# Runge-Kutta stages completed in PSUM, and two layer norms reordered

## What was changed

In the recurrence a stage's state is no longer put together by VectorE. The linear term (in units of the stage's step over 64) is written by VectorE straight into the `score` bank, ahead of TensorE, which adds drive, coupling and, by a float32 product with the negative unit matrix, the cubic term. The bank then holds the stage's state in its own unit. In stages 1 to 3 of a step ScalarE takes both tanhs and a square from PSUM, and VectorE forms `cub` from the square. The last stage's state is clipped by VectorE into `q_group` and goes on from there. Two to four unread matmuls at seven of the 16 stages are left out, and a few slots of filling work move. In the first layer norm ScalarE normalises half of the tiles, and the first projections start on high parts; in the second, VectorE normalises two tiles, its other work there is reordered, the first three hidden blocks start on high parts alone, and 15 unread matmuls become 8.

```diff
...
-        UNREAD_AT = {0: 2, 1: 4, 2: 4, 12: 2, 13: 2, 14: 2, 15: 2}
-        EXPAND_AT, GELU_AT, HIGH_AT = (7, 9), (8, 12), (10, 13)
+        EARLY_FILL = {5: 2, 6: 2, 9: 2, 10: 2, 11: 2}
+        EXPAND_AT, GELU_AT, HIGH_AT = (6, 7), (9, 13), (10, 14)
...
+            own.step(nc.gpsimd.memset(neg_eye[:], 0.0))
+            own.wait()
+            nc.gpsimd.affine_select(out=neg_eye[:], in_=neg_eye[:], compare_op=ALU.not_equal, fill=-1.0, base=0,
+                                    pattern=[[-1, P]], channel_multiplier=1).then_inc(eye_ready, 1)
...
+            act.wait_ge(tok_shift_ready, 1)
+            for g in range(G // 2, G):
+                nc.scalar.activation(x_norm[:, g], x_tok[:, g], ACT.Identity, bias=tok_shift[:, g:g + 1],
+                                     scale=tok_rstd[:, g:g + 1]).then_inc(late_normed, 1)
             x1_high(0)
             weights_high(0, 1)
             weights_high(0, 2)
             x1_high(1)
-            weights_high(0, 3)
...
-                for g in range(h * G // 2, (h + 1) * G // 2):
+                for g in range(h * G // 2 if h else FIRST_G, (h + 1) * G // 2):
                     nc.scalar.activation(x2_norm[:, g], acc[:, g], ACT.Identity, bias=tok_shift[:, g:g + 1],
                                          scale=tok_rstd[:, g:g + 1]).then_inc(x2_normed, 1)
...
+            def tanh_of(src, unit):
+
+                nc.scalar.activation(th16[:].rearrange("p (k b) -> p k b", k=KB), src, ACT.Tanh, scale=unit).then_inc(th16_ready, 1)
+                nc.scalar.activation(th32[:].rearrange("p (k b) -> p k b", k=KB), src, ACT.Tanh, scale=unit).then_inc(th32_ready, 1)
+
...
-                    act.wait_ge(q_ready, i * (4 * UNROLL) + n + 2)
-                    src = (qs[:, s] if s < 3 else qn[:]).rearrange("p k b -> p (k b)")
-                    nc.scalar.activation(th16[:], src, ACT.Tanh).then_inc(th16_ready, 1)
-                    nc.scalar.activation(th32[:], src, ACT.Tanh).then_inc(th32_ready, 1)
+                    if s == 3:
+                        act.wait_ge(q_clipped, i * UNROLL + u + 2)
+                        tanh_of(q_group[:, :, u], Q_UNIT[3])
+                    else:
+                        act.wait_ge(coupled, i * (4 * UNROLL) + n + 1)
+                        src = score[:, n % 2, 0:KB * B]
+                        tanh_of(src.rearrange("p (k b) -> p k b", k=KB), Q_UNIT[s])
+                        nc.scalar.activation(square_q[:], src, ACT.Square, scale=Q_UNIT[s] * (STAGE_H[s] / 3.0) ** 0.5
+                                             ).then_inc(square_ready, 1)
             act.wait_ge(q_clipped, T + 1)
...
+            first_weights = wqk_pair[:, 0].rearrange("p c (k w d) -> p c k w d", k=KB, w=2)
+            for h in range(NH):
+                uses = USE_PROJ[0][2 * h:2 * h + 2]
+                s = slice(h * HALF, (h + 1) * HALF)
+                for use in uses:
+                    pe.wait_ge(free[bank_of(use)], 1)
+                pe.wait_ge(w_high_ready, 1)
+                for c, x_part in ((0, 0), (1, 0), (0, 1)):
+                    if c:
+                        pe.wait_ge(split_ready, 1)
+                    if x_part:
+                        pe.wait_ge(x1_ready, h + 1)
+                    for n in range(KB):
+                        if (c, x_part) == (0, 0):
+                            pe.wait_ge(x1_high_ready, h * KB + n + 1)
+                        for w, use in enumerate(uses):
+                            last = mm(bank[bank_of(use)][:], first_weights[:, c, n, w], x1_pair[:, x_part, n, s],
+                                      (c, x_part, n) == (0, 0, 0), (c, x_part, n) == (0, 1, KB - 1))
+                            if x_part and n == KB - 1:
+                                last.then_inc(full[bank_of(use)], 1)
...
-                    pe.wait_ge(x2_normed, g + 1)
+                    if g < FIRST_G:
+                        pe.wait_ge(first_normed, g + 1)
+                    else:
+                        pe.wait_ge(x2_normed, g - FIRST_G + 1)
...
-            unread(spare[:], 15)
+            unread(spare[:], 8)
             pe.wait_ge(late_loaded, 9 * 16)
...
+                s = slice(h * HALF, (h + 1) * HALF)
+
+                def weights(m, c, k):
+                    return f1_pair[:, m // (MB // 2), c, k, m % (MB // 2) * P:(m % (MB // 2) + 1) * P]
+
+                pe.wait_ge(mlp_split, 2)
+                for k in range(KB):
+                    pe.wait_ge(x1_high_ready, (NH + h) * KB + k + 1)
+                    for m in range(FIRST_M):
+                        dst = fill(USE_F1[h][m]) if k == 0 else bank[bank_of(USE_F1[h][m])]
+                        mm(dst[:], weights(m, 0, k), x1_pair[:, 0, k, s], k == 0, False)
+                        mm(dst[:], weights(m, 1, k), x1_pair[:, 0, k, s], False, False)
+                pe.wait_ge(x1_low_ready, (h + 1) * KB)
+                for m in range(FIRST_M):
+                    use = USE_F1[h][m]
+                    for k in range(KB):
+                        last = mm(bank[bank_of(use)][:], weights(m, 0, k), x1_pair[:, 1, k, s], False, k == KB - 1)
+                    last.then_inc(full[bank_of(use)], 1)
+                for m in range(FIRST_M, MB):
+                    if m == MB // 2:
+                        pe.wait_ge(mlp_split, 7)
+                    use = USE_F1[h][m]
+                    dst = fill(use)
+                    sum3(dst[:], [(f1_pair[:, m // (MB // 2), :, k, m % (MB // 2) * P:(m % (MB // 2) + 1) * P],
+                                   x1_pair[:, :, k, s]) for k in range(KB)]).then_inc(full[bank_of(use)], 1)
 
...
+            def couple(dst, part, src):
+
+                for ob in range(KB):
+                    for k in range(KB):
+                        last = mm(dst[:, ob * B:(ob + 1) * B], part[:, k, ob * P:(ob + 1) * P], src[:, k * B:(k + 1) * B],
+                                  False, False, skip_group_check=True)
+                return last
+
+            def subtract_cubic(dst, stages):
+
+                pe.wait_ge(cub_ready, stages)
+                return mm(dst[:, 0:KB * B], neg_eye[:], cub[:], False, False, skip_group_check=True)
+
+            pe.wait_ge(eye_ready, 2)
             pe.wait_ge(drive_low, KB * NH)
             with pe.Fori(0, T // UNROLL) as i:
                 for n in range(4 * UNROLL):
                     dst = score[:, n % 2]
+                    stages = i * (4 * UNROLL) + n + 1
+                    early = EARLY_FILL.get(n, 0)
+                    pe.wait_ge(lin_ready, stages)
                     for c in range(2):
                         mm(dst[:, 0:KB * B], scaled_eye[:],
-                           drive_pair[:, c, bass.ds(i * UNROLL + n // 4, 1)].rearrange("p a n -> p (a n)"), c == 0, False,
+                           drive_pair[:, c, bass.ds(i * UNROLL + n // 4, 1)].rearrange("p a n -> p (a n)"), False, False,
                            skip_group_check=True)
-                    pe.wait_ge(th16_ready, i * (4 * UNROLL) + n + 1)
-                    for parts, src, ready in ((coup_parts, th16, None), (coup_parts[0:1], thlo, lo_ready)):
-                        if ready is not None:
-                            pe.wait_ge(ready, i * (4 * UNROLL) + n + 1)
-                        for part in parts:
-                            for ob in range(KB):
-                                for k in range(KB):
-                                    last = mm(dst[:, ob * B:(ob + 1) * B], part[:, k, ob * P:(ob + 1) * P],
-                                              src[:, k * B:(k + 1) * B], False, False, skip_group_check=True)
+                    pe.wait_ge(th16_ready, stages)
+                    for part in coup_parts:
+                        couple(dst, part, th16)
+                    fill_in(i, n, FILL[n][:early])
+                    if n % 4 == 0:
+                        subtract_cubic(dst, stages)
+                        pe.wait_ge(lo_ready, stages)
+                        last = couple(dst, coup_parts[0], thlo)
+                    else:
+                        pe.wait_ge(lo_ready, stages)
+                        couple(dst, coup_parts[0], thlo)
+                        last = subtract_cubic(dst, stages)
                     last.then_inc(coupled, 1)
-                    for what, part in FILL[n]:
-                        if what == "logits":
-                            if part == 0:
-                                pe.wait_ge(q_clipped, i * UNROLL + 1)
-                            logits(part)
-                        elif what == "hidden":
-                            if part == 0:
-                                pe.wait_ge(q_low_ready, i * KB + KB)
-                            hidden(part)
-                        elif what == "mask":
-                            if part % 4 == 0:
-                                pe.wait_ge(dropx_ready, i * 2 + part // 4 + 1)
-                            drop(part)
-                        else:
-                            m = part // 6
```

(222 more changed lines are left out.)

128 lines of the change are left out of this document (64 added, 64 removed).

## The computation

```python
def forward(x, cond, ...):                 # x (32, 32, 256), cond (32, 256)
    # 1. adaLN transformer block: 16 heads of 128, MLP 256 -> 1024 -> 256
    ada = (cond @ ada_w + ada_b)           # shift1, scale1, gate1, shift2, scale2, gate2
    x1 = ln(x) * (1 + scale1) + shift1
    y = x + gate1 * attention(x1 @ qkv_w + qkv_b) @ out_w
    x2 = ln(y) * (1 + scale2) + shift2
    y = y + gate2 * (gelu(x2 @ ffn_w1 + b1) @ ffn_w2 + b2)
    # 2. minGRU over the 32 tokens, residual
    drive = x + min_gru(y)
    # 3. recurrence over the 32 tokens, state q, p of (32, 256), from q = p = cond
    def derivative(q, p, drive):
        dq = q - q ** 3 / 3 - p + drive + tanh(q) @ coupling.T + bias
        dp = 0.08 * (q + 0.7 - 0.8 * p)
        return dq, dp
    for t in range(32):                    # classical RK4, DT = 0.01
        k1 = derivative(q, p, drive[t]); k2 = derivative(q + DT/2 * k1q, p + DT/2 * k1p, ...)
        k3 = derivative(q + DT/2 * k2q, ...); k4 = derivative(q + DT * k3q, ...)
        q = clip(q + DT/6 * (k1q + 2*k2q + 2*k3q + k4q), -20, 20)    # p likewise
        trace[t] = q
    # 4. block-sparse FFN on every q: the best 4 of 16 blocks of 64 hidden units
    return drive + (gelu(trace @ W1.T) * mask(top4(softmax(trace @ Wr.T + br)))) @ W2.T
```

## Where the time went without the edit

| | |
|---|---|
| median of 3 runs | 507.73 us (506.69 to 507.78) |
| the profiled execution | 506.6 us, span 504.7 us |
| busy, share of the span | PE 89%, DVE 85%, ACT 63%, POOL 9% |
| 25 to 226 us (attention) | PE 196.9 of 201 us, DVE 155.0 |
| 226 to 250 us (second layer norm) | PE 19.0 of 24 us, DVE 22.3, ACT 14.0 |
| 340 to 460 us (recurrence) | PE 100.9 of 120 us, DVE 118.0, ACT 68.4 |
| granted TensorE clock, whole run | 0.993 of full speed |

### One profiled run, no edit

How to read it: one execution, slowest core, us unless ns; L and a number is a source line. 1 busy time by engine, 2 the same in 40 slices (tenths; PEclk the granted TensorE clock), 3 DMA queues, 4 the chain that set the end, 5 groups by cost and what they waited for, 6 DMA issues and landing times.

```text
span 504.7 us, 13764 instructions
## 1 busy us (share of the span) xinstructions
PE 451.4 (89%) x5021; PEld 308.2 (61%) x5021; DVE 428.6 (85%) x1688; ACT 318.4 (63%) x886; POOL 47.9 (9%) x77
## 2 busy tenths in 40 slices
PE   3999999999999999997899997988888888888887
PEld 3645766567646765566445443866666666666666
DVE  4969885788676976989997787999999999999994
ACT  1378864788387848785496936565564656556563
POOL 3001240224021222032000000000000000000000
PEclk9999999999999999999999999799999999999999
DMA  8982410100102000000000000000000000000000
GB/s 298 419 323 64 128 41 23 62 21 21 63 21 63 0 0 1 1 2 1 1 1 1 0 0 1 3 2 0 1 11 1 11 0 11 1 11 11 1 10 23
DMA packets 10130, 20.87 MB, mean 41 GB/s; under 512 B 1456, under 2 KB 4720, under 8 KB 9456
## 3 DMA queue, kind: packets, MB, share of 16 engines
q1 hardware_dynamic: 9536, 19.89, 11.4%
q10 hardware_dynamic: 560, 0.60, 0.3%
HBM read 19.40 MB, written 1.08 MB: 41 GB/s over the span
## 4 chain that ended last, share of the span: by engine, by line
DVE 33%; PE 12%; issue 3%; ACT 2%; DVEq 0%; ACTq 0%
PE bank L835 11%; DVE base L1793 5%; DVE lin L1895 5%; DVE qs L1799 4%; DVE cub L1787 4%; DVE sq L1781 3%; DVE pacc L1905 3%; DVE thlo L1777 2%; DVE qn L1799 1%; DVE big L1835 1%; DVE pacc L1909 1%; DVE ps L1913 1%; DVE q_group L1873 1%; DVE npos L1688 1%; PE score L835 1%
## 5 line engine op out<-in xcount | busy, mean ns | idle before, releaser
L835 PE MATMUL bank<-x,pairs_store 128*128 128x512 f16 x384 | 86.2, 379 | 0.9 <-DVE x L1300 0.9
L835 PE MATMUL score<-th,coup_part 128*128 128x32 f16 x1024 | 46.9, 178 | 20.1 <-ACT th L819 19.2
L835 PEld LDWEIGHTS bank<-x,pairs_store 128*128 128x128 f16 x384 | 37.2, 98 | 43.1 <-DVE x L1300 1.4
L483 POOL TENSOR_TENSOR ptx<-pt,ptx 32x256 f16<-32x256 f32 x64 | 44.1, 688 | 183.8 <-ACT ptx L595 180.2
L835 PEld LDWEIGHTS score<-th,coup_part 128*128 128x128 f16 x1024 | 34.2, 96 | 34.0 <-ACT th L819 32.8
L819 ACT ACTIVATE th<-qs 128x64 f16<-128x64 f32 x96 | 24.4, 255 | 48.0 <-DVE qs L1799 48.0
L553 ACT ACTIVATE big<-bank,head_b 128x512 f16<-128x512 f32 x60 | 39.7, 684 | 19.2 <-PE bank L835 18.8
L835 PE MATMUL bank<-pairs_store,ao_sb 128*128 128x256 f16 x384 | 46.1, 273 | 4.5 <-DVE ao_sb L1464 2.6
L835 PEld LDWEIGHTS bank<-pairs_store,ao_sb 128*128 128x128 f16 x384 | 36.1, 98 | 12.1 <-DVE ao_sb L1464 4.9
L835 PE MATMUL bank<-pairs_store,x 128*128 128x512 f16 x192 | 43.4, 379 | 0.0
L835 PE MATMUL score<-thlo,coup_part 128*128 128x32 f16 x512 | 34.0, 180 | 5.1 <-DVE thlo L1777 0.4
(11 more groups left out here) (222 smaller groups left out, 1055.0 us busy)
## 6 DMA issues: line engine op xcount, KB each, us to landing
wqk_sb<-wqk SPq DMA_DIRECT2D x16, 256.0 KB, 3.4
wv_sb<-wv SPq DMA_DIRECT2D x4, 512.0 KB, 5.4
wo_sb<-wo SPq DMA_DIRECT2D x4, 512.0 KB, 4.4
f_sb<-ffn_w SPq DMA_DIRECT2D x2, 1024.0 KB, 14.3
ao_sb<-xtok SPq DMA_DIRECT2D x4, 256.0 KB, 5.6
big<-ada_w SPq DMA_DIRECT2D x1, 1024.0 KB, 9.1
x_sb<-xT SPq DMA_DIRECT2D x1, 1024.0 KB, 12.9
w_sb<-w1T SPq DMA_DIRECT2D x1, 1024.0 KB, 15.8
```

Source lines behind the costliest of these rows:

```text
L483: nc.gpsimd.tensor_tensor(ptx[s, 1, :, s], pt[s], ptx[s, 0, :, s], ALU.subtract).then_inc(ptx_ready, 1)
L835: return nc.tensor.matmul(dst, lhsT, rhs, start=start, stop=stop, **kw)
```

## A guess before measuring

The prediction took the recurrence's closed loop over three engines, 32 steps of four stages, as most of the time. 507.7 less 9 (recurrence) less 2.5 (layer norms) gave 496 us, 485 to 508 in 8 of 10 cases.

## Timing with the edit

New time over old: 0.9774, so faster.

The changed kernel takes 496.52 us (median of 5 runs, 493.39 to 497.49) against 507.78 us before in the same job: ratio 0.9774, interval 0.9752 to 0.9795, so 11.3 us faster.

A forecast was written before the change was run, and what follows sets the result against it.

The forecast's parts named there:

- The sum of the loop: Recurrence: three stages of 1.26 us plus 1.34 with the clip, 5.12 a step against 5.57, 14 us over 32 steps.
- The slower loop that I feared: Recurrence: float32 product and PSUM reads make a stage 1.46 us, costing 7 us, about 513 us; chance of slower 0.15.
- the longer branch: Recurrence, three stages in four: square behind both tanhs, cubic on VectorE, float32 product on TensorE; such a stage 1.26 us.
- The extra 0.05 us is VectorE's queue: Old recurrence: 1.39 us a stage against a 1.34 loop, the difference put on VectorE's queue of squares, bases and sums.
- TensorE's filling work and the GELUs eat 5 us: Recurrence: waits on TensorE's filling work and ScalarE's GELUs take some 5 of the 14 us saved, leaving 9.
- the 2.5 us of the sum: Both layer norms: two tiles on VectorE save 1.0 us, first hidden products on high parts 1 to 2 more.

## Review

### Why the prediction was right

**The main cause.** The Runge-Kutta loop runs from ScalarE over VectorE and TensorE back to ScalarE, 128 times one after another, and the change takes an instruction of VectorE out of it in three stages of four: the state is finished in PSUM, and ScalarE reads it there. Of the 11.3 us some 10 to 11 are the recurrence's: with the new recurrence alone, the layer norms as before, the kernel took 496.2 us, ratio 0.9785 (0.9767 to 0.9804); with the norms alone 506.1 us, ratio 0.9966. Putting the hop back into the changed kernel, a VectorE copy from PSUM to SBUF ahead of the tanhs in three stages of four, made it 538.1 instead of 496.5 us, slower than the 507.8 of before. The hop itself was 0.26 us in each of 96 stages, 25 of these 42 us; the rest came from ScalarE's reads from SBUF, from the copy's place in VectorE's queue, and from a lower granted clock (0.85 over the recurrence, 0.96 in the changed kernel). By the medians the gain is not even over a step: the first stage, which has no hop left and no square in its chain, fell from 1.44 to 1.11 us, the second and third from 1.35 to 1.25 each, and the one with the clip rose from 1.35 to 1.51. The filling work that moved and the unread matmuls that were left out of the stages came with the new recurrence; no run separates them.

**The sum of the loop was right to the hundredth, but by luck: its terms were wrong and cancelled.** I took 1.26 us for three stages of a step and 1.34 for the one with the clip, 5.12 together. The medians after are 1.11, 1.25, 1.25 and 1.51, also 5.12. The stage with the clip carries the square and the cubic as well as the clip (0.12 + 0.11 + 0.29 + 0.74 and 0.26 for the clip), which I had left out. The first stage of a step squares on VectorE, next to the tanhs, and so has no such branch: 1.11. Inside the 1.25 the same happened: the steps from tanh to tanh to square on ScalarE were 0.12 and 0.10, not 0.17 each, and the way from the cubic over the float32 product to the next tanh was 0.74, not 0.65. The slower loop that I feared, 1.46 us in 96 stages, did not come: the two stages that have just the new branch take 1.25.

**The new branch sets the new loop, in two stages of four.** I named the square, the cubic and the float32 product as the longer branch in three. With that product left out of the last three stages of each step, the second and third fell from 1.25 to about 1.0 us and the kernel to 476.7 us, 20 below the median of the changed kernel and 17 below its profiled execution. The stage with the clip only fell from 1.51 to 1.45, so another wait of nearly that length stands in it; there the clip stood behind other work in VectorE's queue.

**"The extra 0.05 us is VectorE's queue" was wrong.** I read it from a VectorE that was busy 98% of the recurrence. With 10 of its 32 instructions per step left out of the old kernel, as few as the changed kernel has, it was busy 81%, and the time did not move: 506.7 against 506.8 us, ratio 0.9992. The excess over the 1.34 us of the chain is mostly in the first stage of a step, 1.44 us against 1.35, with VectorE relieved too. In that stage TensorE starts its drive product after a wait that the trace only calls issue (0.26 us before the matmul at 382.44, 0.43 before its weight load); what that wait is stays open.

**"TensorE's filling work and the GELUs eat 5 us" was near the right size for a wrong reason.** The later iterations, with all the filling work in them, lost nothing: 20.52 us, four times 5.13. What was lost, 4.1 us, lies in the first two, 23.56 and 21.62 us, where TensorE ran at 0.50 of its clock. It had stood idle for 2.69 us just before. With 12 more unread matmuls in that gap the first two iterations took 2.4 us less in the trace and the kernel 491.8 us, 3.9 less by the ratios. The gap is a part of the cause and not all of it: a stretch at 0.67 of the clock came even without it, and with the new recurrence alone the same gap of 2.69 us went with a loss of 2.2.

**The layer norms gave less than the 2.5 us of the sum**: 1.7 us alone (0.8 to 2.6), and on top of the new recurrence too little to tell (ratio 0.9774 against 0.9785). In the trace of the norms alone the 1.8 us are all the second norm's. The hidden layer started 2.8 us earlier, counted from the first scores of the attention (219.1 against 221.9 us), but then the next product waited 0.9 us more, so 1.8 were kept. The first norm gained up to 1.8 us (first scores at 27.14 instead of 28.93) in the changed kernel's trace, whose first projections ran at full clock; with the lower clock there, 29.61 against 29.46, it gained nothing. I put both the norms' gain and the loss in the recurrence somewhat too large, and these two errors cancel in part as well, so 496.5 against 496 owes something to luck.

### What to carry to other kernels

In a loop over several engines, write down which instruction waits for which and sum the starts; a busy share of 98% on an engine in the loop is no proof that it sets the pace, and unloading it may give nothing, as it did here for VectorE. Take a hop out of the loop, here by finishing the state in PSUM where ScalarE reads it, even where that adds a product to the engine with the most work, and add up each stage by itself, since one with a clip or without a square has another chain. When a faster loop begins with a wait of TensorE, look at the granted clock behind it: filling that wait was worth another 3.9 us by the ratios, of which the traces show 2.4.

### What the runs showed of the hardware

- ScalarE on 128x64 values: a float16 tanh takes 224 ns reading PSUM (after) and 255 ns reading SBUF (before), and the next instruction starts 0.10 to 0.12 us after it instead of 0.15 to 0.17. The Trainium skill (VectorE: DVE Perf Modes, the section on the TRN2 errata) gives ScalarE a smaller fixed cost from PSUM than from SBUF, 172 against 224 cycles; by that page the difference is an estimated 43 ns at its 1.2 GHz. The traces agree in direction and measure 31.
- TensorE's granted clock fell to 0.50 behind 2.69 us of idling at the start of the recurrence, and the first two iterations then took 4.1 us more than two later ones, in a loop where TensorE is 98% busy. The kernel before idled 2.60 us there, fell to 0.63 and 0.69 in the two windows of 5 us behind it, and lost some 0.5 us, with TensorE 84% busy in its loop. A stretch of 0.67 was left when the gap was filled. With the old order of the first norm as with the new one, some executions show a clock of 0.50 to 0.66 at 20 to 24 us, while TensorE was busy; no run here tells what sets that off.
- The low clock also came in the middle of the recurrence, where TensorE's waits for other engines were at most 0.5 us: 0.79 from 420 to 460 us in the execution with the hop put back, 0.91 in the one with VectorE relieved, 1.00 in the changed kernel.
- A float32 product of 128x128 by 64 columns is recorded as two matmuls and, from its start to the start of the tanh that reads its result, took 0.47 us; four float16 matmuls of 32 columns took 0.28 us to the start of the tanh in the kernel with that product left out.
